# A recurrent layer with a gated choice of eight matrices: gates in the order forget, forget, input, input; eight split buffers in the first gate; chunk-wise beginnings; GpSimd sums x; all factors of the output land at once

## What was changed

- **Gate order.** The weight tiles of `f` and `i` run as f, f, i, i instead of f, i, f, i. ScalarE does the decay (`decay`) of two k between the two f and the two i. The product of beta with xc is done by GpSimd (`scaled`) instead of VectorE, from four buffers instead of two.
- **Split buffers.** The first 8 weight tiles of each half (`gate` on tile 0) have a split buffer each; the four new ones lie in the tensors `qt1` and `qt2`, which `out` of the half before reads.
- **Chunk-wise beginnings.** `together` is also used for the first 3 tiles of `gate` in the second half, the first 3 tiles of `gate` on the second tile of each half, and the first 2 of `f`; the chunks of both tiles of xc come in a mixed order (`XORD`).
- **Layernorm.** GpSimd sums x over the channel chunks (`add_x`) instead of VectorE, and for tile 2 subtracts the mean (`center`); the two copies of the sums by ScalarE are gone. VectorE's sums of tile 2 move behind the third `combine`, its scaling behind the sixth and seventh.
- **Factors.** `out` multiplies by g (`OG`) and adds x (`OX`). g gets 16 buffers, in `q2`, instead of 4 or 8, and x gets 10 in the first half and 16 in the second instead of 6 and 10; they are loaded at the start of `out`, with semaphores by pairs of tiles.

```diff
 NR = 4
-PRE = 4
+PRE = (4, 3)
+PREB = 3
+PRE2 = 2
 PRE3 = 3
 WROWS = 168
...
     W20[_h] = len(ITEMS)
-    for _k in range(8):
-        ITEMS.append(("f", _h, _k, 0, (0, 1)))
-        ITEMS.append(("i", _h, _k, 0, (0, 1)))
+    for _k in range(0, 8, 2):
+        ITEMS += [("f", _h, _k, 0, (0, 1)), ("f", _h, _k + 1, 0, (0, 1))]
+        ITEMS += [("i", _h, _k, 0, (0, 1)), ("i", _h, _k + 1, 0, (0, 1))]
     W30[_h] = len(ITEMS)
     ITEMS += [("out", _h, _m, 0, (0, 1)) for _m in range(8)]
...
     if u < W20[h]:
-        return (u - V0[h]) % NR
+        return u - V0[h] if u - V0[h] < 2 * NR else (u - V0[h]) % NR
     return (u - W20[h]) % NR
...
-        _wb = ring(_u) + (4 if _u < V0[_it[1]] + 24 and ring(_u) >= 2 else 0)
+        _r = ring(_u)
+        _steps = ((2 * _r, 2 * _r + 1) if _r < NR else (20 + _r,),)
+        _wb = _r % NR + (4 if _u < V0[_it[1]] + 24 and _r % NR >= 2 else 0)
     for _hs in _steps:
...
+    if _it[0] == "out":
+        for _x in range(24, 28):
+            _bl[_x] = GEND[_u]
...
+BUF_X = [(0, 1, 2, 3, 4, 5, 6, 7, 8, 9, 0, 1, 6, 7, 8, 9)[_q] if _q < 16 else _q - 16
+         for _q in range(32)]
+
+
+XORD = ((0, 0), (0, 1), (0, 2), (1, 0), (1, 1), (0, 3), (1, 2), (1, 3),
+        (0, 4), (1, 4), (0, 5), (1, 5), (0, 6), (1, 6), (0, 7), (1, 7))
...
+        def split_buf(r):
+
+            if r < 2:
+                return bs1[r][:, :], bs2[r][:, :]
+            lo = (r - 2 if r < NR else r - NR) * D
+            if r < NR:
+                return bc1[:, lo:lo + D], bc2[:, lo:lo + D]
+            return qt1[:, lo:lo + D], qt2[:, lo:lo + D]
+
...
 
         def HB(t, k):
-            return slot((4, 9, 10, 11, 12, 13, 14, 15)[k] if t % 2 else
+            return slot((14, 15, 4, 9, 10, 11, 12, 13)[k] if t % 2 else
                         (0, 1, 2, 3, 5, 6, 7, 8)[k])
 
         def SQ(t, k):
-            return slot((22 if t % 2 else 14) + k % 2)
-
-        def S1S(t):
-            return SQ(t, 1)
+            return slot((24, 22, 14, 22)[t] + k % 2)
+
+        def S1S():
+
+            return slot(21)
 
         def S2S(t):
...
 
         def XC(r):
-            return slot(16 + r % 2)
+            return slot(16 + r % 4)
 
         def GG(r):
             return slot(20 + r % 2)
 
         def OG(q):
-            return slot((16, 17, 18, 19, 2, 3, 7, 8)[BUF_G[q]])
+            return f32(cols(q2[q % 16 // 8], q % 8))
 
         def OX(q):
-            return slot((4, 9, 10, 11, 12, 13, 0, 1, 5, 6)[BUF_X[q]])
+            return slot((4, 9, 16, 17, 18, 19, 10, 11, 12, 13, 0, 1, 5, 6, 2, 3)[BUF_X[q]])
 
         def Y1(tt, k):
...
                 if W_FREE[u] > 0:
                     sync.wait_ge(p_b2, W_FREE[u])
-                if kind in ("f", "i") and m == 1:
+                if kind in ("f", "i") and u - W20[h] in (2, 3):
                     sync.wait_ge(p_df, 56 * (h + 1))
                 if kind == "gate" and h == 1 and m in (2, 3) and u < V0[1] + 4:
-                    sync.wait_ge(v_o2, 16)
+                    sync.wait_ge(d_out[m - 1], 32)
                     sync.wait_ge(v_y, 16)
                 sync.dma_start(out=piece_buf(u), in_=piece(piece_row(u)),
...
                 sync.dma_start(out=PCL(tt, k), in_=tile(pcD, k, 2 * h + tt),
                                ).then_inc(d_pc[8 * tt + k], 16)
 
-            def load_gates(r):
+            def load_xc(r):
                 h, q = divmod(r, 16)
-                k, tt = divmod(q, 2)
-                if q >= 2:
-                    sync.wait_ge(v_u, r - 1)
+                if q >= 4:
+                    sync.wait_ge(p_bx, r - 3)
                 else:
                     sync.wait_ge(mm, GEND[W20[h] - 1])
-                sync.dma_start(out=XC(r), in_=tile(pcD, k, 2 * h + tt),
-                               ).then_inc(d_xc[r % 2], 16)
+                sync.dma_start(out=XC(r), in_=tile(pcD, q // 2, 2 * h + q % 2),
+                               ).then_inc(d_xc[r % 4], 16)
+
+            def load_gg(r):
+                h, q = divmod(r, 16)
                 if q >= 2:
...
             def load_g(q):
                 h, p = divmod(q, 16)
-                last = before(BUF_G, q)
-                if last is not None and last // 16 == h:
-                    sync.wait_ge(v_o2, last + 1)
-                elif BUF_G[q] < 4:
-                    sync.wait_ge(v_u, 16 * (h + 1))
+                if p == 0:
+                    sync.wait_ge(mm, GEND[W30[h] - 1])
                     for j in range(4):
-                        if p == 0:
-                            sync.wait_ge(d_gs[j], 64 * (h + 1))
-                else:
-                    sync.wait_ge(v_scan, 16 * (h + 1))
+                        sync.wait_ge(d_gs[j], 64 * (h + 1))
...
                 elif BUF_X[q] < 2:
                     sync.wait_ge(a_e2, 16 * (h + 1))
                 elif BUF_X[q] < 6:
+                    sync.wait_ge(p_bx, 16 * (h + 1))
+                elif BUF_X[q] < 10:
                     sync.wait_ge(v_y, 16 * (h + 1))
                 else:
                     sync.wait_ge(v_scan, 16 * (h + 1))
                 sync.dma_start(out=OX(q), in_=tile(xT, p // 2, 2 * h + p % 2),
-                               ).then_inc(d_x[BUF_X[q]], 16)
-
-            def factors(h, m):
-                for q in (16 * h + 2 * m, 16 * h + 2 * m + 1):
...
+                            load_xc(r + q)
+                    if v in (14, 18, 22):
+                        load_gg(r + v - 10)
+                        load_gg(r + v - 9)
+                    if v in (12, 16, 20):
+                        load_gg(r + v - 10)
+                        load_gg(r + v - 9)
 
                     if v == 22:
-                        load_gates(16 * h + 14)
-                        load_gates(16 * h + 15)
-                        for q in range(16 * h, 16 * h + 4):
-                            load_g(q)
-                            if q % 16 < 2:
-                                load_x(q)
+                        load_x(r)
+                        load_x(r + 1)
+                        for q in range(4):
+                            load_g(r + q)
+                        for q in range(2, 6):
+                            load_x(r + q)
+                        load_gg(r + 14)
+                        load_gg(r + 15)
...
                         if h == 0:
                             for k in range(KC):
                                 load_hb(2, k)
-                        for q in range(16 * h + 2, 16 * h + 4):
-                            load_x(q)
-                    if v == 23:
-                        factors(h, 2)
+                        for q in range(6, 10):
+                            load_g(r + q)
+                            load_x(r + q)
+                        for q in range(10, 16):
+                            load_g(r + q)
                 if h == 1:
-                    for m in range(3, 8):
-                        factors(1, m)
-            for s in range(10):
-                sync.wait_ge(d_out[s], 16 * BUF_X.count(s))
+                    for q in range(26, 32):
+                        load_x(q)
+            for m in range(8):
+                sync.wait_ge(d_out[m], 64)
 
 
         @block.tensor
         def _(tensor):
             def split_of(u):
-                r = ring(u)
-                if r < 2:
-                    return bs1[r][:, :], bs2[r][:, :]
-                lo = (r - 2) * D
-                return bc1[:, lo:lo + D], bc2[:, lo:lo + D]
+                return split_buf(ring(u))
 
             def pair(g, k):
...
 
             def ln_rows(t):
 
-                tensor.wait_ge(a_sc, 2 * (t + 1))
-                tensor.matmul(S1P, meanw[:, :], S1S(t), start=True, stop=True).then_inc(t_ln, 1)
+                tensor.wait_ge(p_s1, P_S1[t])
+                if t == 0:
+                    tensor.wait_ge(v_s1, 2)
+                elif t < 3:
+                    tensor.wait_ge(v_cen, 8 * t)
+                else:
+                    tensor.wait_ge(p_cen, 8)
+                tensor.matmul(S1P, meanw[:, :], S1S(), start=True, stop=True).then_inc(t_ln, 1)
+                tensor.wait_ge(v_s2, 7 * (t + 1))
                 tensor.matmul(S2P, meanw[:, :], S2S(t), start=True, stop=True).then_inc(t_ln, 1)
 
             tensor.wait_ge(p_init, 2)
             ln_rows(0)
             for h in range(2):
-                v = V0[h]
-                if h == 0:
-                    together(0, PRE)
-                    v = PRE
-                for u in range(v, V0[h] + 24):
+                together(V0[h], PRE[h])
+                for u in range(V0[h] + PRE[h], V0[h] + 8):
                     unit(u)
                     if u == V0[h] + 4:
                         ln_rows(2 * h + 1)
+                together(V0[h] + 8, PREB)
+                for u in range(V0[h] + 8 + PREB, V0[h] + 24):
+                    unit(u)
                 for c in range(32 * h, 32 * h + 32):
                     b, n = divmod(c, 8)
                     if n != 1:
...
```

(219 more changed lines are left out.)

84 lines of the change are left out of this document (43 added, 41 removed).

## What the kernel has to compute

```python
xn = _layernorm(x, axis=-1)                        # x: (8, 2048, 1024), float32
# s: recurrent part
proj = einsum('btc,ec->bte', xn, w_in); gate, xa = split(proj, 2)
xc = causal_conv4(xa, w_conv) + b_conv             # depthwise
g = einsum('bte,fe->btf', xc, w_gates) + b_gates; forget, inp = split(g, 2)
alpha = exp(-8.0 * softplus(forget_base) * sigmoid(forget))
beta = sqrt(1.0 - alpha ** 2 + 1e-06)
u = beta * sigmoid(inp) * xc
h_t = alpha_t * h_{t-1} + u_t                      # associative_scan over tokens
s = einsum('bte,ce->btc', gelu(gate) * h, w_out)
# g: per output channel the one of 8 matrices whose selector logit is largest
logits = einsum('bsi,ki->bsk', xn, sel_w) + sel_b  # (tokens, 1024, 8)
comp = einsum('bsi,noi->bsno', xn, comp_w) + comp_b
g = silu(comp picked by argmax(logits))
out = x + s * g
```

## Baseline

| | us |
|---|---|
| median of 3 runs | 2379.52 (2378.52 to 2538.74) |
| the profiled execution: its time | 2377.41 |
| the profiled execution: span of its slowest core (core 1) | 2375.6 |
| TensorE busy (matmuls), of 9744 matmuls | 2257.9 (95%) |
| VectorE busy | 1256.3 (53%) |
| ScalarE busy | 817.8 (34%) |
| GpSimd busy | 1629.5 (69%) |
| DMA: all bytes moved | 270.61 MB, mean 114 GB/s |

### Its profile

One profiled execution on the slowest core, in us unless ns is written; L12 is line 12 of the kernel. 1 busy time (PEld: TensorE's weight loads), 2 busy tenths in 40 slices (PEclk: granted clock), 3 DMA queues, 4 the chain that ended last, 5 costly groups with the idle time before them and its releaser, 6 DMA issues.

```text
span 2375.6 us, 31935 instructions; the slowest of 8 cores (2357.6 to 2375.6 us)
## 1 busy us (share of the span) xinstructions
PE 2257.9 (95%) x9744; PEld 1847.5 (78%) x9744; DVE 1256.3 (53%) x1732; ACT 817.8 (34%) x1054; POOL 1629.5 (69%) x838
## 2 busy tenths in 40 slices
PE   4899999999999999999578999999999999999997
PEld 2678888888888888788456888888888888887886
DVE  5665444444454354547656754535444444445475
ACT  5642222222222222367336432232222222224670
POOL 2448987987988898633124498889889888985331
PEclk9899999999999999999798999999999999999999
DMA  5653232222222222535664432222223222225347
GB/s 157 163 134 98 95 101 71 98 80 85 95 87 89 89 89 71 186 107 142 178 221 159 142 107 89 89 89 89 71 89 107 71 94 102 72 84 182 115 134 230
DMA packets 94774, 270.61 MB, mean 114 GB/s; under 512 B 10512, under 2 KB 10640, under 8 KB 94608
## 3 DMA queue, kind: packets, MB, share of 16 engines
q1 hardware_dynamic: 80784, 243.40, 32.3%
q10 hardware_dynamic: 13824, 25.17, 3.0%
HBM read 234.98 MB, written 33.55 MB: 113 GB/s over the span
## 4 chain that ended last, share of the span: by engine, by line
PE 75%; DVE 10%; issue 4%; ACT 4%; DMA 4%; POOL 1%; SPq 0%; DVEq 0%; ACTq 0%; POOLq 0%
PE pg L639 21%; PE pg L641 21%; PE pg L705 16%; PE pg L708 16%; DVE wc L1300 2%; DVE pg L1309 1%; DVE pg L1288 1%; DVE sm L1291 1%; DVE qt L1313 1%; DMA sm<-xT 1%; DMA wp<-wall 1%; DMA msk<-xT 1%; DVE q L1143 0%; ACT bc L774 0%; DMA q<-pcD 0%
## 5 line engine op out<-in xcount | busy, mean ns | idle before, releaser
L639 PE MATMUL pg<-q,bs 128*128 128x512 f32 x2304 | 912.5, 396 | 43.9 <-DVE q L1143 22.8
L641 PE MATMUL pg<-q,bs 128*128 128x512 f32 x2304 | 907.3, 394 | 0.0
L1076 POOL TENSOR_TENSOR bs<-wp,bs 128x1024 fp32r<-128x1024 f32 x160 | 390.3, 2446 | 350.8 <-ACT bs L774 350.8
L639 PEld LDWEIGHTS pg<-q,bs 128*128 128x128 f32 x2304 | 439.2, 191 | 150.5 <-issue 59.8
L641 PEld LDWEIGHTS pg<-q,bs 128*128 128x128 f32 x2304 | 439.8, 191 | 91.4 <-issue 0.8
L1236 DVE SCALAR_TENSOR_TENSOR msk<-pg,selbd,sm 128x512 uint8<-128x512 f32 x192 | 144.2, 751 | 404.5 <-PE pg L641 404.3
L1076 POOL TENSOR_TENSOR bc<-wc,bc 128x1024 fp32r<-128x1024 f32 x128 | 307.2, 2400 | 53.7 <-ACT bc L774 53.7
L774 ACT ACTIVATE bc<-wc 128x1024 fp32r<-128x1024 f32 x128 | 135.7, 1060 | 590.5 <-POOL wc L1089 516.0
L774 ACT ACTIVATE bs<-wp 128x1024 fp32r<-128x1024 f32 x160 | 169.4, 1059 | 487.4 <-POOL wp L1061 436.9
L1061 POOL TENSOR_TENSOR wp<-wp 128x1024 f32<-128x1024 f32 x112 | 266.6, 2403 | 11.0 <-DMA wp<-wall 11.0
L1076 POOL TENSOR_TENSOR bx<-wc,bx 128x1024 fp32r<-128x1024 f32 (+1 forms) x128 | 233.2, 1843 | 0.0
(11 more groups left out here) (149 smaller groups left out, 3221.3 us busy)
## 6 DMA issues: line engine op xcount, KB each, us to landing
wp<-wall SPq DMA_DIRECT2D x200, 512.0 KB, 4.1
wc<-wall SPq DMA_DIRECT2D x128, 512.0 KB, 4.3
wk<-wall SPq DMA_DIRECT2D x24, 512.0 KB, 4.7
ggD<-wp ACTq DMA_DIRECT2D x32, 256.0 KB, 4.0
pcD<-sm SPq DMA_DIRECT2D x16, 512.0 KB, 3.8
gD<-sm ACTq DMA_DIRECT2D x32, 256.0 KB, 3.0
wk<-pcD SPq DMA_DIRECT2D x32, 256.0 KB, 5.2
wk<-ggD SPq DMA_DIRECT2D x32, 256.0 KB, 5.2
```

What stands on the lines that cost most here:

```text
L639: tensor.matmul(bank[:, :], w1[:, k * P:(k + 1) * P], x1, start=(k == 0), stop=False)
L641: return tensor.matmul(bank[:, :], w2[:, k * P:(k + 1) * P], x2, start=False, stop=(k == KC - 1))
L1076: gpsimd.tensor_tensor(two, src, f32(one), OP.subtract).then_inc(p_b2, 1)
```

## Forecast, written ahead of the run

The prediction took TensorE to bound the kernel almost everywhere, with some 135 us of the 2375.6 us span lost. Gains of 70 us against 4 us of cost gave 2313 us, range 2294 to 2340 us.

## On the chip

The kernel needs nearly the same time, 0.44% more.

The changed kernel takes 2395.85 us (median of 20 runs, 2381.25 to 2661.87); the kernel before took 2379.48 us beside it (median of 20). In some runs of either kernel the cores of one die show a lower granted clock and the time is longer; all ratios here leave such runs out. The ratio of the two kernels is 1.0044, with a 95% interval of 1.0027 to 1.0061: the changed one is slower by 0.4%, some 10 us, where 66 us of gain were forecast. The profiled execution took 2387.48 us, with a span of 2385.9 us on its slowest core.

What follows compares the result with a forecast made beforehand.

Steps and rivals of the forecast that it cites:

- The 16 us of the first combines: Start of out: TensorE's 16.0 us wait behind tile 2's layernorm sums goes, as these follow the third combine; 16 us gain.
- the 12 us for the last recurrences: Waits for last recurrences (16.8 us) and the half clock behind: decay before input gates, one VectorE operation less; 12 us gain.
- The 14 us from waits for GpSimd's splits: TensorE's split waits of 11.9 and 8.8 us mostly go through eight buffers, earlier splits and loads; 14 us gain.
- The 15 us from taking three weight tiles along chunk by chunk: Gate on each second tile: three weight tiles together take 32 more matmuls along in each; 15 us gain.
- the 10 us from earlier statistics: Both halves and the first layernorm: statistics come earlier; an estimated 10 us more gain.
- the 21 us that the prediction itself counted as lost there: Second tiles' normalized chunks come one by one, so 46 and 47 matmuls are lost; 21 us.
- The 3 us from taking the first two `f` together: Beginning of the gates: two f weight tiles taken together; 3 us gain.
- The 4 us booked as cost for GpSimd's new work: GpSimd's new adds ahead of splits, and beta times xc ahead of the splits for out; 4 us cost.
- The rival in the prediction: GpSimd delays splits at each start, tile 2's centring is late; first point and a third remain: 2345 us; no chance given.

## Afterwards

### Why the prediction was wrong

The prediction said 2313 us (2294 to 2340), 66 us less, from five terms of gain (70 us) and one of cost (4 us); it named waits that come back and left nothing for them in the sum. The kernel came out 0.44% slower, some 10 us (interval 0.27% to 0.61%).

**The main cause is the new gate order, f, f, i, i, with the decay between, and the place of the loads that feed its recurrence.** With the order alone put back (and GpSimd's product moved behind the split that fits it) and all else as changed the kernel took 0.38% less than before instead of 0.44% more (ratio 0.9962, 0.9948 to 0.9975): the order costs some 19.5 us, twice the whole loss. It is not the whole miss: even with the old order only 9 of the 66 us are gained, since most of the other terms below did not come.

The prediction booked the order as part of 12 us of gain, since "decay is done before the input gates". The wait that it named, for the last recurrences, did fall (16.8 to 6.6 us). The step that failed is the one behind it: it left out that ScalarE's order is fixed and that the input gates' eviction now stands behind the decay. The decay of sixteen activations and two table loads of 1.28 us is in both kernels, but now it waits for VectorE's products of the channel chunk two before, and these need input gates that are evicted in the turn before. TensorE waited 32.2 us for these evictions. In the trace one turn of that chain, from the first eviction of input gates at 1065.28 us to the same at 1100.01 us, takes 34.7 us, where TensorE has 29.4 us of work. Before, all four evictions stood ahead of the decay, a turn took 29.2 us and TensorE ran through.

- *12 us of it is the place of the loads.* The loads of the gated factor stood in the queue behind weight loads which waited, through GpSimd's and ScalarE's splits, for the decay of the turn before; the next decay waited for these loads. With the loads one weight tile earlier the kernel took 0.5% less (ratio 0.9994 against 1.0044). TensorE still waited 28.9 us for these evictions, of 32.2 us, and a turn still took 33.3 us: with the loads out of the way VectorE's operations ran beside GpSimd's splits and took 7.8 us more in a turn than at their shortest, against 2.5 us before the move.

- *The 16 us of the first combines, behind the layernorm sums, were right.* The wait is gone. The first half's `out` went only from 87.8 to 78.0 us, since waits of 8.9 us and 2.3 us for the late evictions and splits came in at its head.

- *In `out` the 12 us for the last recurrences turned into a loss.* The second half's `out`, which had no layernorm in it to win from, grew from 69.3 to 78.6 us. With the order put back it is still 78.5 us: VectorE then waited 5.0 us for GpSimd's product of beta and xc and 5.4 us for a tile of the gated factor, loaded behind ten tiles of g and x. With that pair of loads ahead of them `out` took 73.2 us instead of 78.5 us. So the early loads of all factors cost 5 to 6 us in each half (82.0 to 76.0 us in the first), by the order of the queue and not by the bytes: these are 270.61 MB before and after. The last 4 us (73.2 against 69.3) may be GpSimd's product; no run shows it.

- *The 14 us from waits for GpSimd's splits did not come.* They went from 20.7 to 25.2 us. Eight buffers took the wait of 5.0 us behind the first four weight tiles away, but `together` needs all of its splits at its first chunk (12.3 of the 25.2 us are waits at the first chunks of the second tiles), and in the second half GpSimd's centring now stands ahead of the third split (5.3 us).

- *The 15 us from taking three weight tiles along chunk by chunk, and the 10 us from earlier statistics, were wrong in their premise.* Together they are more than the 21 us that the prediction itself counted as lost there. I read the waits for chunks as the bound of the stage, from 15 matmuls in 14 us and 66 in 26 us. They were real and they went (22.8 to 6.5 us), but the two stages went only from 185.1 to 183.7 us and from 158.9 to 162.5 us. TensorE still waits at their end for evictions of `xa` (4.3 us before, 4.2 us after), which stand behind the Strassen-Winograd forms in the order of ScalarE and VectorE. Taken together, the three weight tiles give all their results at the same time, and ScalarE stood 8.2 us at the first eviction with the forms behind it. With the three one after the other again the kernel took 7.6 us less (ratio 1.0012 against 1.0044), at most some 3 us in a half by this cause. With the last chunk ready 2.8 us earlier instead the kernel took the same time (ratio 1.0037). That the chain of forms, evictions and convolution sets the end of these stages is what these rows point to; no run shortened it alone.

- *The 3 us from taking the first two `f` together were too low for what the beginning of the gates had to give.* With the order put back the gates take 118.4 and 118.3 us against 124.3 and 124.6 us before, 6 us in each half. There the pair is an `f` and an `i`, and the 6 us hold the mixed order of the chunks too; the two were not parted.

- *The 4 us booked as cost for GpSimd's new work left out another place in the queue.* In the second half loads of x waited 15.3 us in the queue for stores of the output, and the next weight tile behind them; TensorE waited 14.8 us for GpSimd's sum. With these loads two weight tiles later the wait was 7.2 us, but the kernel took only some 4 us less (ratio 1.0027 against 1.0044), which is within the intervals.

The rival in the prediction named GpSimd as what holds TensorE up and gave 2345 us. GpSimd had a part (the splits, the sum), but the engine that turned the balance is ScalarE, in the one place the prediction booked as a gain. The gains that the trace did confirm (16 us of combines, 12 us of the gates' beginnings) are in the best of these kernels: with the order put back and the last pair of gg loads ahead of those of g and x it took 0.64% less than before (ratio 0.9936, 0.9912 to 0.996), and even there 7 us came back as a longer beginning of the second half, with a wait of 8.3 us for the first chunk of tile 2, whose statistics a shorter `out` no longer hides.

### What to carry to other kernels

A wait that TensorE shows is worth its time only if the engine behind it isn't also the one that ends the stage: follow the in-order programs of ScalarE and VectorE to the end of the stage before booking it. For each load moved or added, write down what the queue waits for ahead of it and whether that wait hangs, over other engines, on the load itself; such a circle doesn't deadlock, it runs slow. And work put ahead of an eviction is work in TensorE's bank cycle: compare the time from one eviction to the next with the matmuls between them.

### What the runs showed of the hardware

I had not expected how much VectorE's operations on two SBUF tiles lengthen beside GpSimd's. The scan of 128x512 takes 1.28 us, and 3.17 us while GpSimd runs a split; the add of two tiles in SBUF takes 0.69 us, and 2.24 us beside one. This is not new with the change: of the 32 scans 6 took over 2 us before and 3 in the changed kernel. VectorE and GpSimd of the changed kernel:

```profile
1039.95 3.17 DVE L1400 TENSOR_TENSOR_SCAN wc<-sm,wc 128x512 f32<-128x512 f32 x1 [0.17 <-DVE sm L1391]
...
1047.03 1.28 DVE L1400 TENSOR_TENSOR_SCAN wc<-sm,hcarry 128x512 f32<-128x512 f32 x1
```

```profile
1039.18 2.85 POOL L1114 TENSOR_TENSOR bs<-wp,bs 128x1024 fp32r<-128x1024 f32 x1
```

```profile
15.82 0.69 DVE L1217 TENSOR_TENSOR wk<-wk,sm 128x512 f32<-128x512 f32 x1 [1.84 <-POOL wk L1142]
...
17.03 2.24 DVE L1217 TENSOR_TENSOR wk<-wk,sm 128x512 f32<-128x512 f32 x1
```

A scan of the kernel before:

```profile
1052.93 3.08 DVE L1300 TENSOR_TENSOR_SCAN wc<-sm,hcarry 128x512 f32<-128x512 f32 x1
```

The scan of the changed kernel that began 0.8 us behind the split ended 1.1 us after it, near its own length of 1.28 us; the split itself took 2.85 us instead of 2.42 us, with another operation of VectorE ahead of it. The Trainium skill, "SBUF — State Buffer", section "Who interferes with whom", says that a VectorE instruction with two inputs in SBUF contends with a GpSimd instruction that reads SBUF; it calls the shared port pair an exclusive lock and says that the order of issue decides who blocks. Both cases here agree with that (the scan reads `wc` and `sm`). In the first layernorm the wait of TensorE for the sum of x, most of which GpSimd took over, is 19.4 us and no shorter than the 18.4 us before: VectorE waited 1.84 us for GpSimd's part, and its own last add took 1.6 us more beside a split.
